# Deformable attention gathered by ramps and row differences, with the queries along the columns

## The chip, the cores and the metric

The kernel runs on one NeuronCore of one Trainium2 chip. The metric is the device time of one launch in microseconds (us). Five engines run their own instruction streams and meet at semaphores: TensorE (PE; its weight loads are shown as PEld), VectorE (DVE), ScalarE (ACT), GpSimd (POOL) and SyncE (SP), which starts the DMAs.

## The reference

32 sequences of 128 tokens by 128 channels pass six blocks, each followed by a residual and a layer norm: causal self-attention with ALiBi, cross-attention to 77 context rows, a mixture of 8 experts, linear attention, **deformable cross-attention**, and a squared-ReLU layer followed by a spiking rule. The change is in the fifth. With 16 heads of 8 channels and 5 sample points each, it computes:

```
K, V, Qp = ctx @ Wk.T + bk, ctx @ Wv.T + bv, x @ Wq.T + bq        # 77 rows of K and V per sequence
off = Qp @ Woff.T + boff                                          # 80 = 16 heads x 5 points
loc = mod(ramp5 + off + token, length - 1)
ix  = (((loc / 76) * 2 - 1 + 1) * 77 - 1) / 2
x0  = floor(ix); w1 = ix - x0; w0 = 1 - w1
sk  = 0.5 * (w0 * K[x0] + w1 * K[x0 + 1])                         # rows outside 0..76 count as zero
sv  = 0.5 * (w0 * V[x0] + w1 * V[x0 + 1])
out = (softmax_5(Qp/sqrt(8) . sk) @ sv) @ Wo.T + bo
```

So for each token, head and point a row of K and V is read at a fractional place, between two rows of a table of 77.

## The kernel before, in words

**Groups and halves.** The 32 sequences are 8 groups of B = 4 (T = 512 tokens). A group goes through an x half (blocks 1 to 3) and a y half (blocks 4 to 6). `run` issues, on every engine, first the x half of group 0, then a loop of 7 in which the x half of group i+1 and the y half of group i are interleaved, then the y half of the last group alone. The order is one list, ORDER, made by `schedule()`: the x steps are load, prep1, the 22 steps ("a1", i) of self-attention, kv2 and prep2, the 22 steps ("a2", i) of cross-attention, gates, and the steps ("m", i) of the experts; the table `after` there says which y steps follow which x step. Each engine issues its part of every step in this order and waits only where a semaphore says so. PSUM has eight banks; `plan_products` gives each product its bank, and `Banks` counts the turns: TensorE waits until a bank is emptied before it writes it.

**The deformable block (y half).** q5 projects the queries twice, once with channels on partitions (q5T, for the offsets) and once with tokens on partitions (q5). Four steps `place` on DVE work out ix in f32 for 80 points per token; the last one floors it, forms the weights w0 and w1 (w01), and writes into uu, per point, u = x0 - 38 and u squared. The step uT transposes uu. `table` (x half, during the experts) makes for each sequence a table `tab` of 96 rows, in which row r holds rows r-1 and r of K and V side by side (4E = 32 columns per head), split into three bf16 parts that add up to the f32 value.

**The heads.** The step ("head", h), 17 of them, does for head h and points n = 0..4:
- `spread` on TensorE: a matmul of `pick` (96x96, f16) with uT (512 columns) writes 2*key*u - u*u for all 96 keys and 512 tokens into bank 4 or 5, in turn;
- the hit tile: relu(that + 1 - key*key), which is 1 where key = x0 and 0 elsewhere, in bf16, on ACT (line 780), or for one point in five of heads 2 to 14 on DVE (line 1277);
- `gather` for the head before: with the hit tile as the stationary operand (96x128) and `tab` as the moving one (32 columns), three matmuls per sequence and point add the three parts up: 12 small matmuls behind each `spread`. Tokens come out on partitions;
- `weight` on DVE (line 1183) multiplies the two gathered rows by w0 and w1; POOL (line 890) adds them into kvs.

Every four heads `score` and `mix` on DVE multiply by the queries, reduce, take the softmax over 5 points (Exp on ACT) and sum the values into o5. c5T transposes o5, y5 projects it, norm5 follows. Heads 0 and 1 are in the step kv2, heads 2 to 15 among the a2 steps, head 16 after xT2; the scores and mixes run between a2 step 4 and m step 1; c5T is at m 3, h6 at m 7, y6 at m 8 and the output at m 13.

## Time and profile before

The median of three runs is 2114.15 us (2110.02 to 2116.19). The profile is one further execution; its own time is the span.

| | before |
|---|---|
| median of three runs | 2114.15 us |
| span of the profiled execution | 2111.3 us |
| PE busy, matmul / weight load | 1788.0 us (85%) / 1325.9 us (63%) |
| DVE busy | 1474.8 us (70%) |
| ACT busy | 1008.4 us (48%) |
| POOL busy | 574.8 us (27%) |
| mean clock granted to TensorE | 0.915 of full speed |

Busy time counts an engine's instructions. Matmuls are pipelined, so a row of matmuls is best read by the distance between starts, not by the mean of one. In the profile an f32 matmul that isn't a transpose appears as two matmul records and two weight loads. "Idle before" is how long an engine stood before an instruction, and the name behind the arrow is what ended it.

### The profile page before, as it was taken

What the parts mean: (1) busy time and instruction counts of PE and PEld (TensorE: products, weight loads), DVE (VectorE), ACT (ScalarE), POOL (GpSimd) and SP (SyncE); (2) the same over time, 40 slices, a digit from 0 to 9 for tenths busy, and PEclk for the clock granted to TensorE, in tenths of its full rate; (3) what the DMA queues carried; (4) which work ended last, traced back from release to release, by engine and by line L of the source; (5) the groups of instructions that cost most, each with busy time, mean ns of one, the idle gap of its engine ahead of it and who ended that gap; (6) DMA issues with size and microseconds to landing.
All of it is one profiled execution on the core that took longest, in us unless ns stands there. A gap on an engine that the chain in (4) does not pass through costs nothing. (4 is left out here: it accounts for less than half of the span.)

```text
span 2111.3 us, 46167 instructions
## 1 busy us (share of the span) xinstructions
PE 1788.0 (85%) x16160; PEld 1325.9 (63%) x16160; DVE 1474.8 (70%) x3791; ACT 1008.4 (48%) x1911; POOL 574.8 (27%) x817
## 2 busy tenths in 40 slices
PE   7889789987989879898898978898798987988593
PEld 4656667665766667666575666766576756766352
DVE  4545857678677777669676696767777786766565
ACT  4433466435663456524564346634475345642261
POOL 7203432033410633006220243204341062300020
PEclk9889989999999989999899999999899998999655
DMA  6000000000000000000000000000000000000000
GB/s 200 1 1 1 1 2 2 1 15 1 2 2 1 15 1 2 2 15 1 2 2 1 15 1 2 2 1 15 1 3 2 6 11 2 2 2 6 1 2 5
DMA packets 14696, 18.43 MB, mean 9 GB/s; under 512 B 1001, under 2 KB 11657, under 8 KB 14057
## 3 DMA queue, kind: packets, MB, share of 16 engines
q1 hardware_dynamic: 14440, 15.14, 2.4%
q8 instruction: 147, 2.41, 0.5%
q14 instruction: 109, 0.88, 0.1%
HBM read 13.04 MB, written 2.10 MB: 7 GB/s over the span
## 5 line engine op out<-in xcount | busy, mean ns | idle before, releaser
L780 ACT ACTIVATE hit<-ps,keys 96x512 bf16<-96x512 f32 x536 | 344.6, 680 | 117.5 <-PE ps L448 107.1
L843 POOL TENSOR_TENSOR KM<-kT,early 128x512 f32<-128x512 f32 (+1 forms) x256 | 222.9, 881 | 602.3 <-ACT kT L728 579.7
L448 PEld LDWEIGHTS ps<-tab,hit 96*128 96x128 bf16 x7680 | 298.3, 101 | 93.8 <-issue 35.6
L448 PE MATMUL ps<-uT,pick 96*96 96x512 f16 x640 | 289.7, 455 | 34.3 <-ACT hit L780 24.9
L890 POOL TENSOR_TENSOR scratch<-scratch 128x160 f32<-128x160 f32 x256 | 142.9, 559 | 637.8 <-DVE scratch L1183 637.8
L448 PE MATMUL ps<-pt,VM 96*128 96x128 f32 (+1 forms) x2048 | 289.2, 289 | 9.7 <-ACT pv L717 7.7
L448 PE MATMUL ps<-tab,hit 96*128 96x32 bf16 x7680 | 296.4, 180 | 0.0
L448 PEld LDWEIGHTS ps<-pt,VM 96*128 96x128 f32 (+1 forms) x2048 | 265.6, 203 | 16.6 <-ACT pv L717 12.6
L448 PE MATMUL ps<-xT,w_fc 128*128 128x512 f32 x512 | 241.4, 610 | 25.6 <-ACT hT L752 25.6
L752 ACT ACTIVATE hT<-ps 128x512 f32<-128x512 f32 x256 | 151.2, 597 | 233.2 <-PE ps L448 233.0
L448 PE MATMUL ps<-KM,qT 128*128 128x308 f32 (+1 forms) x512 | 232.2, 544 | 34.5 <-DVE Pq L982 10.9
L448 PEld LDWEIGHTS ps<-w_proj,hT 128*128 128x128 f32 x2048 | 235.9, 192 | 16.3 <-issue 16.3
L1183 DVE TENSOR_TENSOR scratch<-ps,w 128x320 f32<-128x320 f32 x256 | 124.5, 489 | 173.3 <-PE ps L448 173.1
L448 PE MATMUL ps<-w_proj,hT 128*128 128x128 f32 x2048 | 237.8, 275 | 0.0
L701 ACT ACTIVATE Pq<-Pq 128x512 f32<-128x512 f32 (+1 forms) x256 | 139.4, 545 | 180.7 <-POOL Pq L870 160.3
L492 PEld LDWEIGHTS ps<-early,Pq 128*77 128x77 f32 (+1 forms) x1024 | 125.4, 147 | 137.5 <-ACT pt L690 50.6
L492 PE MATMUL ps<-early,Pq 128*77 128x128 f32 (+1 forms) x1024 | 164.1, 284 | 52.9 <-ACT pt L690 39.9
L690 ACT COPY pt<-ps 128x512 f32<-128x512 f32 (+1 forms) x256 | 148.3, 579 | 113.0 <-PE ps L492 110.5
L448 PEld LDWEIGHTS ps<-xT,w_fc 128*128 128x128 f32 x512 | 86.7, 193 | 141.6 <-ACT hT L752 101.9
L870 POOL TENSOR_TENSOR Pq<-Pq,mx 128x512 f32<-128x512 f32 x128 | 138.9, 1085 | 133.4 <-DVE mx L978 133.2
L1083 DVE SCALAR_TENSOR_TENSOR xb<-ps,gw,xb 128x128 f32<-128x128 f32 x224 | 63.1, 344 | 91.1 <-PE ps L448 89.7
L448 PEld LDWEIGHTS ps<-KM,qT 128*128 128x128 f32 x512 | 81.8, 195 | 71.1 <-issue 24.7
(164 smaller groups left out, 2376.7 us busy)
## 6 DMA issues: line engine op xcount, KB each, us to landing
xin<-in_x_dram SPq DMA_DIRECT2D x8, 256.0 KB, 3.7
w_fc<-in_L_ffn_fc_w_dram SPq DMA_DIRECT2D x1, 2048.0 KB, 24.9
out_dram<-xs SPq DMA_DIRECT2D x16, 128.0 KB, 2.5
late<-in_late_dram SPq DMA_DIRECT2D x1, 1453.0 KB, 12.8
ctxin<-in_ctx_dram SPq DMA_DIRECT2D x8, 154.0 KB
hT<-in_mask_BxS_if_dram SPq DMA_DIRECT2D x1, 1232.0 KB, 13.2
bias<-in_c_bias_dram SPq DMA_DIRECT2D x1, 1024.0 KB, 9.7
pick<-in_c_pick_dram SPq DMA_DIRECT2D x1, 720.0 KB, 20.3
```

Of the source, the lines that this page charges most:

```text
L448: return pe.matmul(o, lhsT, rhs, start=start, stop=stop)
L492: m = pe.transpose(ap(("PT", s, k))[0:nk, n * P:(n + 1) * P], Pq[:, k % 4, n, 0:nk], ident[:, :])
L690: act.copy(dst, ap(name) if src is None else src).then_inc(em(name), 1)
L701: act.activation(Pq[:, k % 4, :, 0:nk], Pq[:, k % 4, :, 0:nk], ACT.Exp).then_inc(probs.sem, 1)
L752: act.activation(hT[:, e % 2, c, :], ap(name), ACT.Gelu).then_inc(em(name), 1)
L780: act.activation(hit[:, j % NHIT, :], ap(("hit", j))[0:NKP, :], ACT.Relu, bias=hitbias[:, :]).then_inc(em(("hit", j)), 1)
L843: pool.tensor_tensor(KM[:, i % 4, :, 0:nk], spread_rows(kT[:, b * nk:(b + 1) * nk], HC), headmask[:, c * HC:(c + 1) * HC].unsqueeze(2).bro ...
L870: pool.tensor_tensor(Pq[:, k % 4, :, :], Pq[:, k % 4, :, :], mx[:, k % 4, :].unsqueeze(2).broadcast_to([P, HC, P]), ALU.subtract)\
L890: pool.tensor_tensor(kvs[:, h % HH, 2 * p:2 * p + 2, :, :].rearrange("q b n e -> q (b n) e"), gwt[:, k % 4, :, :, 0, :].rearrange("q b n e ...
L1083: m = dve.scalar_tensor_tensor(out=ys[:, b, :], in0=ap(name)[:, b * P:(b + 1) * P], scalar=gw[:, b, e:e + 1], in1=(ys if e else xs)[:, b, ...
L1183: dve.tensor_tensor(gwt[:, k % 4, :, :, :, :].rearrange("q t n s e -> q t (n s) e"), src, bc(w, 2 * E), ALU.mult).then_inc(em(name), 1)
```

## The change

**A ramp in the place of a hit.** For a table of 78 rows, the place ix (clipped to -2..78) gives for row r the ramp clip(ix + 1 - r, 0, 1): 1 for rows wholly passed, 0 for rows not reached, the fraction at one row. If the table holds the differences of neighbouring rows (`steps`), the sum over r of ramp times difference is the interpolated row; the product w0*row + w1*next row and its weighting go away. The place is split in three bf16 parts (uu); `pick` adds them and 1 - r in one matmul, with a row of ones in uT.

**The queries along the columns.** In `gather` the stationary operand is now a block of `steps` (78 rows by 32 columns, f32: one head and three of zeros around it) and the moving one a ramp tile of 78x128, f32. The output is 32 partitions (four heads, of which the zeros leave the others alone) by 128 tokens, and four passes r = 0..3 add up to all 128 channels. Keys go to bank 6, values to bank 7.

**The fetches.** The step ("head", h) becomes ("fetch", k), k = 0..21: `gather` for fetch k-2 (32 f32 matmuls), then four `spread` matmuls for fetch k, whose four tiles use banks 4, 5, 4, 5. Tile 0 of each is clipped by DVE in one operation; tiles 1 to 3 are taken by ACT with Relu and then clipped in place by POOL (min 1). Fetches 0 and 1 are in kv2, fetch k at a2 step k-1. Every four fetches one point n is complete: DVE multiplies the keys by qT2 (prod5), ACT copies the values (sv).

**Scores and shares.** `soft` (after xT2) makes the scores of all heads with 20 matmuls of prod5 with headmask, multiplies them by 0 times ix and adds (so that a place that isn't finite stays so), and does one softmax over everything. `share` (m 0) transposes the shares, widens them to 128 channels by five matmuls with the new constant `widen`, and multiplies them with the values. y5 (m 1) adds the five points up in the projection, with 20 matmuls. q5, scale5, the scores, mixes and c5T are gone; norm5 and all behind it, up to the output, stand three m steps earlier. `table` has two operations per sequence in the place of six.

```diff
-    for j in range(HS):
-        banks.product(("hit", j), 4 + j % 2)
-    for h in range(H):
-        for p in range(2):
-            banks.product(("G", h, p), 6 + p)
+    for j in range(HS):
+        banks.product(("place", j), 4 + j % 2)
+    for n in range(NS):
+        banks.product(("keys", n), 6)
+        banks.product(("values", n), 7)
...
-        ("a1", 18): [("place", 3)], ("a1", 20): ["uT"], "kv2": [("head", 0), ("head", 1)], ("a2", 1): [("head", 2)],
...
+        ("a1", 18): [("place", 3)], ("a1", 20): ["uT"], "kv2": [("fetch", 0), ("fetch", 1)],
+        "xT2": ["soft"], ("m", 0): ["share"], ("m", 1): ["y5", "norm5"], ("m", 2): ["norm5b"], ("m", 3): ["xT5"],
+        ("m", 5): ["h6"], ("m", 6): ["square", "y6", ("spikes", 0), ("spikes", 1)], ("m", 7): [("spikes", 2)],
+        ("m", 8): [("spikes", 3)], ("m", 9): [("spikes", 4)], ("m", 10): ["out"],
     }
+    for k in range(2, FETCH + LAG):
+        after[("a2", k - 1)] = [("fetch", k)]
...
-        tab = sb("tab", [NKP, B, 3, H, 4 * E], BF16)
+        steps = sb("steps", [NR, B, 2 * H * 4 * E])
+        uT = sb("uT", [NPART + 1, 2, T], BF16)
+        ramps = sb("ramps", [NR, RINGS, T])
...
+            def gather(g, k):
+                n, r = divmod(k, 4)
+                for kv, name in ((0, ("keys", n)), (1, ("values", n))):
+                    if r == 0:
+                        pe.wait_ge(em(name), bank_free(g, name))
+                    for b in range(B):
+                        for t in range(4):
+                            at = kv * 4 * D + (4 * t + r) * 4 * E
+                            m = mm(ap(name)[4 * E * t:4 * E * (t + 1), b * P:(b + 1) * P], steps[:, b, at:at + 4 * E],
+                                   ramps[:, (4 * k + t) % RINGS, b * P:(b + 1) * P], start=(b == 0 and r == 0),
+                                   stop=(r == 3), shared=True)
+                    if r == 3:
+                        m.then_inc(wr(name), 1)
...
+                    if k >= LAG:
+                        first_tile = ("place", 4 * (k - LAG))
+                        pe.wait_ge(em(first_tile), product_read(g, first_tile))
+                        pe.wait_ge(ramp_p.sem, ramp_p.at(g, 3 * (k - LAG + 1)))
+                        gather(g, k - LAG)
+                    if k < FETCH:
+                        for t in range(4):
+                            spread(g, 4 * k + t)
...
+                elif step == "soft":
+                    by_head = ap("scores5")[:, 0:B * HS].rearrange("p (b h n) -> p b n h", b=B, n=NS)
+                    for b in range(B):
+                        for n in range(NS):
+                            m = mm(by_head[:, b, n, :], prod5[:, n, b * P:(b + 1) * P], headmask[:, :])
...
+                    for b in range(B):
+                        for n in range(NS):
+                            m = mm(ap("y5")[:, b * P:(b + 1) * P], pv5[:, n, b * P:(b + 1) * P], w5_o[:, :],
+                                   start=(n == 0), stop=(n == NS - 1))
...
+                    if k < FETCH:
+                        for t in range(1, 4):
+                            name = ("place", 4 * k + t)
+                            act.wait_ge(wr(name), product_done(g, name))
+                            act.activation(ramps[:, (4 * k + t) % RINGS, :], ap(name)[0:NR, :], ACT.Relu)\
+                                .then_inc(em(name), 1)
...
+                        pool.wait_ge(em(("place", j)), read)
+                        pool.tensor_scalar(ramps[:, j % RINGS, :], ramps[:, j % RINGS, :], 1.0, 0.0, ALU.min, ALU.max)\
+                            .then_inc(ramp_p.sem, 1)
...
+                    if k < FETCH:
+                        name = ("place", 4 * k)
+                        dve.wait_ge(wr(name), product_done(g, name))
+                        dve.tensor_scalar(ramps[:, 4 * k % RINGS, :], ap(name)[0:NR, :], 0.0, 1.0, ALU.max, ALU.min)\
+                           .then_inc(em(name), 1)
```

## Rows read from the trace of the kernel before

**Rows 1.** The page: busy time of the engines, and TensorE's granted clock in slices
```profile
PE 1788.0 (85%) x16160; PEld 1325.9 (63%) x16160; DVE 1474.8 (70%) x3791; ACT 1008.4 (48%) x1911; POOL 574.8 (27%) x817
PEclk9889989999999989999899999999899998999655
```

**Rows 2.** One loop period by stage: stretch, length, busy us per engine, clock, DMA
```profile
1017.50:1029.80 12.30, 10.16 (x88) 5.77 (x88) 5.69 (x29) 7.67 (x13) 3.70 (x9) 0.77 0.00 0
1029.80:1114.20 84.40, 77.82 (x1142) 61.87 (x1142) 61.09 (x141) 57.67 (x112) 26.50 (x45) 0.94 0.01 2
1114.20:1195.80 81.60, 74.17 (x464) 53.30 (x464) 55.30 (x173) 27.65 (x45) 2.06 (x4) 0.97 0.04 10
1195.80:1270.00 74.20, 58.54 (x326) 43.37 (x326) 61.82 (x134) 32.84 (x70) 38.72 (x43) 0.93 0.01 1
```

**Rows 3.** Timeline of PE in a2: start, us, instructions; a head's first set, and what follows the fifth
```profile
1080.58 0.38 PE L448 MATMUL ps<-uT,pick 96*96 96x512 f16 x1
1080.80 0.46 PE L448 MATMUL ps<-tab,hit 96*128 96x32 bf16 x12
...
1083.48 0.77 PE L448 MATMUL ps<-KM,qT 128*128 128x308 f32 x2
```

**Rows 4.** Timeline of PE in stage m: dense f32 matmuls
```profile
1153.30 3.60 PE L448 MATMUL ps<-xT,late 128*128 128x512 f32 x8
1156.73 3.69 PE L448 MATMUL ps<-xT,w_fc 128*128 128x512 f32 x8
...
1163.83 3.74 PE L448 MATMUL ps<-w_proj,hT 128*128 128x128 f32 x32
1167.40 3.69 PE L448 MATMUL ps<-xT,w_fc 128*128 128x512 f32 x8
```

**Rows 5.** Timeline of PE in the prologue of a2: the first head, without gathers
```profile
1019.25 0.60 PE L448 MATMUL ps<-uT,pick 96*96 96x512 f16 x2
1020.67 0.42 PE L448 MATMUL ps<-uT,pick 96*96 96x512 f16 x1 [0.82 <-ACT hit L780]
...
1021.86 0.42 PE L448 MATMUL ps<-uT,pick 96*96 96x512 f16 x1 [0.20 <-ACT hit L780]
...
1025.86 1.09 PE L453 MATMUL ps<-early,xs 128*128 128x128 f32 x4
```

**Rows 6.** Groups by shape on ACT, DVE, POOL: busy us, mean ns of one, idle before
```profile
L780 ACT ACTIVATE hit<-ps,keys 96x512 bf16<-96x512 f32 x536 | 344.6, 680 | 117.5 <-PE ps L448 107.1
...
L1277 DVE TENSOR_SCALAR hit<-ps,keys 96x512 bf16<-96x512 f32 x104 | 76.8, 738 | 1.3
...
L822 POOL TENSOR_TENSOR xb<-xs,rows 128x512 f32<-128x512 f32 x24 | 26.2, 1090 | 103.9 <-DVE xs L960 103.9
...
L1120 DVE TENSOR_TENSOR w<-scratch 128x320 f32<-128x320 f32 x8 | 3.9, 492 | 0.3
...
L806 POOL MEMSET cT<- 128x512 f32 x1 | 0.5, 524 | 0.0
```

**Rows 7.** Timeline of PE at the start of stage m, with its waits
```profile
1116.18 1.81 PE L448 MATMUL ps<-tab,hit 96*128 96x32 bf16 x60
1117.83 2.02 PE L448 MATMUL ps<-w_gate,xT 128*128 128x128 f32 x8
...
1129.81 1.99 PE L448 MATMUL ps<-xT,w_fc 128*128 128x512 f32 x4 [1.60 <-ACT hT L752]
```

**Rows 8.** The last group alone: stretch with busy us and clock; timeline of PE
```profile
1960.00:2030.00 70.00, 45.84 (x570) 29.77 (x571) 38.22 (x98) 28.18 (x43) 9.47 (x16) 0.54 0.00 1
...
2039.77 0.64 PE L448 MATMUL ps<-uT,pick 96*96 96x512 f16 x1
...
2040.57 0.64 PE L448 MATMUL ps<-uT,pick 96*96 96x512 f16 x1
...
2061.75 2.17 PE L448 MATMUL ps<-tab,hit 96*128 96x32 bf16 x72
2070.85 1.11 PE L662 MATMUL ps<-early,o 128*128 128x128 f32 x4 [6.93 <-DVE o L1208]
```

366 lines of the change are left out of this document (158 added, 208 removed), and 3 rows, old and new, of the table after.

## The prediction

> **What bounds the kernel now.** I read the busy shares first, then a table of one loop period by stage, then the instructions of TensorE (PE) in order of time. PE is busy 85% of the span, VectorE (DVE) 70%, ScalarE (ACT) 48%, GpSimd (POOL) 27%, and the clock granted to PE is at 8 or 9 tenths until the last three slices, which have 6, 5 and 5 [rows 1]. One period of the loop, in which the x half of one group and the y half of the group before it are interleaved, takes 252.5 us and falls into four stages [rows 2]: the start of the cross-attention (12.3), its 22 steps a2 (84.4), the experts m (81.6) and the load with a1 (74.2). PE is busy 77.8 of 84.4 us in a2 and 74.2 of 81.6 us in m; no other engine passes 62 there. So in these two stages a microsecond of PE added is a microsecond of time, and one taken from DVE or ACT is worth only the few PE waits that it ends. In a1 PE is busy 58.5 of 74.2 and DVE 61.8: there DVE's chains hold PE up.
>
> The work that the change touches is short in a2: one `pick` matmul and 12 table matmuls follow each other 5 times between 1080.58 and 1083.48 us, 0.58 us for each set, of which the `pick` matmul takes about 0.24 and the 12 table matmuls 0.34, that is 0.028 us each [rows 3]. Such a table matmul streams 32 bf16 columns. An f32 matmul is two records of each kind. In stage m 32 records of 128 columns take 3.57 us (1163.83 to 1167.40, the end of its row less the overlap), 0.112 us a record and 0.224 us a matmul; the 8 records of the four 512-column projections take 3.43 us, 0.86 us a matmul [rows 4].
>
> **The change part by part**, for one period; the last group, which runs alone, comes after.
>
> *The gathers.* 960 table matmuls a group go (12 in each of 80 sets). In their place stand 640 f32 matmuls (20 fetches x 2 x 4 sequences x 4 heads), each with a stationary block of 78x32 and 128 streamed columns, whose output lies in one quarter of the 128 partitions. No row of before has an f32 matmul that fills only a quarter. From above it is bounded by the full-width one, 0.224 us; from below by the pace at which PE takes pairs of records of small matmuls, 0.028 us, for the two pairs that an f32 matmul needs: 0.056, call it 0.06 us. Between ends this far apart I take 0.112 us, one record's length. The reason is in the order of the code: four consecutive matmuls write four different quarters, so the first record of one can run beside the second record of the matmul before it, but that second record uses the same quarter as its own first and has to wait for it, and what stands behind it waits in order. So two run at a time, not four. 640 x 0.112 = 71.7 us, against 38 at 0.06 and 143 at 0.224.
>
> The Trainium skill, "TensorE: Matmul & The Clock Gate", section "Part 3: Packing small matmuls — row/col tiling", says that matmuls start and end strictly in program order; that rule would be the reason for two at a time. "TensorEngine Tiling (Array Packing)", section "Key Properties", has the tiles work independently, which would give the fourfold overlap of the first rival, and it has a change of tiling mode drain the engine. As an estimate of mine by that page, 40 such changes a group at 0.15 us (the end of a last table matmul behind its start, 0.46 less 11 x 0.028, [rows 3]) would be 6 us a group, some 48 in all, and the sum would be 2657.
>
> *Stage a2.* 70 sets of 0.58 us go: -40.6. Added: the gathers, 71.7; 72 `pick` matmuls at 0.24, +17.3; and a wait in each fetch. The four `pick` matmuls of a fetch use two banks, so the third waits until DVE has read the first. With nothing between them this is the idle of 0.82 us before the third `pick` matmul in the prologue [rows 5]; before, 12 table matmuls lay between two of them. 18 x 0.82 = +14.8; what stands behind it on PE is the next attention step. Nothing hides it, as DVE's clip of 512 elements from PSUM (738 ns) is as long as the hit tile was [rows 6]. Of the 6.6 us in which PE idles now in a2 [rows 2] I give back 4. Sum: 71.7 + 17.3 + 14.8 - 40.6 - 4 = +59.2.
>
> POOL clips 60 tiles a group that it did not touch. Its rows bound one from both sides, 0.52 us (a memset of 512 elements) and 1.09 (an add of two such tensors) [rows 6]. I take 0.8, nearer to a copy with one input. Three of them, 2.4 us, fit in a step of over 5 us, even three of 1.09, and the gathers are two fetches behind: no cost. If the cover were gone, each fetch would wait for what POOL is over its step. ACT has 60 tiles instead of 67, at 680 ns [rows 6]: nothing.
>
> *The prologue of a2.* From 1019.25 to 1025.86, 6.6 us, two sets of five run [rows 5]. Now two fetches of four `pick` matmuls without gathers, about 2.2 us each with DVE taking one of four tiles (the ACT-only pace is 2.61 us from the first to the fifth): -2.2.
>
> *Stage m.* The last head's 60 table matmuls go, 1116.18 to 1117.83: -1.65 [rows 7]. `soft` has 20 f32 matmuls that stream 16 columns behind a full 128-column weight load: between 0.056 and 0.224 us; I take 0.16, since the weight load is that of the full one: +3.2. `share` has four transposes in the place of those of c5T (0), and five 512-column matmuls, +4.3 [rows 4]. `y5` has 20 matmuls instead of 4, 16 x 0.224 = +3.6. New waits: `share` for ACT's copy of the transposed shares, about 0.8 (as the 0.82 of [rows 5]), and y5 for DVE's last product, 0.74 (as the clip) + 0.4 for the hand-over less the 0.9 us of a table matmul that runs then, +0.2. The second wait for the Gelu, 1.60 us [rows 7], goes: the five wide matmuls stand before those that waited. Sum: -1.65 + 3.2 + 4.3 + 3.6 + 0.8 + 0.2 - 1.6 = +8.9. The steps h6, y6, spikes and out move three m steps forward with the same instructions, in a stage in which PE is full: 0. SP's output stores move with them, and its one new load of the constant `widen` stands at the start, far ahead of its reader: 0. DVE is rid of the score, mix and weight steps and of most of the tables, but waits for PE already: 0, and 4 at most.
>
> *Stage a1.* The second projection q5 goes, 8 records of 0.112, -0.9 [rows 4]. The last sampling step has 5 DVE operations instead of 8, 3 x 0.49 [rows 6], in the part of a1 where PE waits for DVE: -1.5. Sum -2.4.
>
> Period: 59.2 - 2.2 + 8.9 - 2.4 = +63.5; seven of them +445 (444.5).
>
> *The last group alone.* Here the clock granted to PE is 0.54, its 1.2 GHz level for most of the stretch, and a set of one `pick` and 12 table matmuls takes 0.80 us (2039.77 to 2040.57) [rows 8]: 80 sets, 64 us. The gathers are dense 128-column matmuls, as in stage m with its 0.97 [rows 2], so I take full speed: 71.7 + 80 x 0.24 + 20 x 0.82 = 107, +43. At the lower level it would be up to 90 more. Behind the last gather the row-wise chain of 7 us (2063.9, the end of its last matmuls, to the idle that ends at 2070.85, [rows 8]) becomes product 0.7, soft 3.2, DVE and ACT chain 3.5, transposes and copy 1.3, wide matmuls 4.3 and last product 1.1, 14 us: +7; y5 +3.6; q5 and sampling -3.4. Sum +50. The first group alone has no y half: 0; POOL's memset of the new table buffer ends before its first masked keys are wanted.
>
> Sum against the profiled execution, whose span is 2111.3: 2111 + 445 + 50 = 2606. The median of the three runs is 2.9 above the span, so 2609.
>
> **The rivals.**
> 1. Four quarters run at once, at 0.06 us a matmul. For it speaks that consecutive matmuls go to four quarters; against it, the two records of each. 33.3 us less in each of 7 periods, and some 20 less in the last group, where thinner work keeps the clock low: 2609 - 253 = 2356.
> 2. Nothing overlaps, 0.224 us, as every f32 matmul of this trace: 8 x 71.7 more, 3182. For it: no row shows two matmuls at once. Against it: none of those rows fills a quarter.
> 3. Faster. A quarter-width matmul costs PE as little as today's table matmul, 0.028 us, 17.9 a group, and other work of PE hides the waits in the fetches. Then a2 changes by 17.9 + 17.3 - 40.6 - 4 = -9.4, a period by -5.0, the last group by about -20: 2059. It decides from 0.035 us a matmul down. For it: PE takes small matmuls at that pace [rows 3]. Against it: these stream four times the columns, in f32, and the wait is in order on PE.
> 4. The change does less than it says (the tiles are clipped on a path that never waits, and DVE's relief pays for PE): within 0.3%. There is no stage in which DVE alone is the bound for long enough.
>
> **How the numbers follow.** Forecast 0.37, rival 1 0.33, rival 2 0.17, rival 3 0.08, no change 0.02; 0.03 lies beyond them. A measurement of this kernel tells about 0.3% from no change. Faster 0.08, same 0.02, slower 0.90. The forecast's own range is 2500 to 2720; the three slower cases lie so far apart that 8 in 10 needs all of them: 2290 to 3200.
>
> **What would show it.** In the trace after: the spacing of the 32 gathers of a fetch (3.6 us by the forecast, 1.9 by rival 1, 7.2 by rival 2); before the third `pick` matmul of each fetch an idle of about 0.8 us that DVE's clip ends; POOL's clip near 0.8 us and no PE wait for it; stage m about 9 us longer; DVE some 30 us a period less busy, without gain. The forecast is wrong if the 32 gathers take under 2.5 or over 5 us, or if a stage other than a2 makes most of the difference.

## The result and the profile after

The changed kernel takes 2626.8 us (median of 4 runs, 2625.8 to 2627.2) against 2114.8 us of the kernel before in the same session: a ratio of 1.243, 95% interval 1.241 to 1.246. The forecast was 2609 us. The total came within 18 us of it, but not by its steps: the gathers cost half of what was forecast, and what they left over was filled by stretches at TensorE's half clock, which the forecast had priced at nothing, and by two waits in each period that it did not have.

The page of the changed kernel, busy time and granted clock, against [rows 1]:

```profile
PE 2185.7 (83%) x19312; PEld 1564.3 (60%) x19312; DVE 1224.7 (47%) x3151; ACT 916.9 (35%) x1857; POOL 718.9 (27%) x1041
PEclk9899797987989798996979979799797988888556
```

DVE is 250 us less busy, and the time is 513.7 us longer. PE is 398 us busier, and its clock row, 9 and 8 almost throughout before, now has a 7 or a 6 in each period. The mean granted clock fell from 0.915 to 0.852. It has two levels, full and half, so some 780 of 2625 us passed at half clock, against some 360 of 2111 before. As an estimate from these numbers, the 420 us more are worth at most 210 us of time, if PE's work alone set the pace in them.

One loop period by stage, cut at the same events as [rows 2] (the first PE instruction on oT, ACT's qT, DVE's last step on xs, the input's transposes, oT again). Columns: stretch, length, busy us by engine, clock, DMA:

```profile
1204.10:1218.50 14.40, 10.11 (x26) 5.12 (x26) 6.31 (x29) 4.83 (x9) 5.76 (x12) 0.62 0.00 1
1218.50:1338.60 120.10, 102.35 (x1584) 76.55 (x1584) 39.45 (x89) 51.30 (x111) 44.27 (x74) 0.88 0.01 2
1338.60:1446.76 108.16, 98.58 (x486) 69.65 (x487) 45.62 (x148) 25.14 (x42) 0.00 (x0) 0.85 0.03 7
1446.76:1518.39 71.63, 55.76 (x319) 41.26 (x319) 61.33 (x130) 32.77 (x70) 38.64 (x43) 0.95 0.00 1
```

| stage | before | after | difference | forecast |
|---|---|---|---|---|
| prologue of a2 | 12.3 | 14.4 | +2.1 | -2.2 |
| a2 | 84.4 | 120.1 | +35.7 | +59.2 |
| m | 81.6 | 108.2 | +26.6 | +8.9 |
| a1 | 74.2 | 71.6 | -2.6 | -2.4 |
| period | 252.5 | 314.3 | +61.8 | +63.5 |

The period shown is one of seven, and that of the kernel before is 2 us longer than its mean. From the first `pick` of the first group to that of the last it is 1726.5 us before (266.2 to 1992.7) and 2171.2 after (265.1 to 2436.3), so the seven periods take 444.6 us more, 63.5 each, the forecast's figure. From there to the end it is 118.6 us before and 188.8 after, 70 more, where the forecast has 54 for this part.

Timeline of PE in a2 of the changed kernel, at full clock. Columns: start, us, instruction, and in brackets the idle time before it and what ended it. The first row stands in the middle of a fetch:

```profile
1246.11 0.62 PE L442 MATMUL ps<-uT,pick 121*78 121x512 bf16 x2
1247.30 0.62 PE L442 MATMUL ps<-uT,pick 121*78 121x512 bf16 x2 [0.56 <-DVE ramps L1268]
1247.76 0.69 PE L442 MATMUL ps<-KM,qT 128*128 128x308 f32 x2
...
1248.72 1.06 PE L442 MATMUL ps<-pt,VM 77*128 77x128 f32 x8
1249.71 1.95 PE L442 MATMUL ps<-ramps,steps 78*32 78x128 f32 x64
1251.59 0.62 PE L442 MATMUL ps<-uT,pick 121*78 121x512 bf16 x2
```

The 32 gathers of a fetch (64 records) take 1.88 us from their start to that of what follows, 0.059 us each. The step takes 5.48 us, with an idle of 0.56 before the third `pick`, where DVE's clip is late. The idle is counted from the modelled end of the second `pick`. By the starts the wait costs more: the third `pick` starts 1.19 us behind the first, and two `pick`s with nothing to wait for take 0.46 (1247.30 to 1247.76), which leaves 0.73 us.

The same place at the beginning of a2, on the half clock:

```profile
1221.66 3.64 PE L442 MATMUL ps<-ramps,steps 78*32 78x128 f32 x64
1225.23 1.07 PE L442 MATMUL ps<-uT,pick 121*78 121x512 bf16 x2
...
1221.66:1240.00 18.34, 17.64 (x207) 11.25 (x206) 3.21 (x8) 4.04 (x8) 4.93 (x8) 0.50 0.01 2
```

The last line is the row of a table of stretches: the granted clock is 0.50 of full speed, TensorE's 1.2 GHz level, although PE is busy 17.64 of 18.34 us. Here the same 32 gathers take 3.57 us. The kernel before has half clock at the same two places of a period, around the beginning and the end of a2, but for 10 us each, as these two rows of its stretches show:

```profile
1024.20:1034.40 10.20, 8.58 (x68) 4.68 (x65) 1.94 (x4) 3.89 (x7) 5.84 (x11) 0.50 0.01 2
1109.90:1119.67 9.77, 8.56 (x137) 7.02 (x138) 6.54 (x31) 4.00 (x6) 2.58 (x5) 0.50 0.01 3
```

In the changed kernel the first of these stretches is from 1211 to 1245, 34 us. In place of the second there are two, from 1337 to 1354 and from 1358 to 1371, 31 us together, over `soft`, the gates, the first projections and `widen`.

Timeline of PE at the start of m, against [rows 7]:

```profile
1339.66 1.11 PE L447 MATMUL ps<-early,xs 128*128 128x128 f32 x4 [5.48 <-DVE xs L982]
1340.56 8.55 PE L442 MATMUL ps<-early,hT 128*128 128x16 f32 x40
...
1350.80 3.56 PE L442 MATMUL ps<-xT,w_fc 128*128 128x512 f32 x4
1356.49 2.74 PE L442 MATMUL ps<-xT,w_fc 128*128 128x512 f32 x4 [2.13 <-ACT hT L768]
...
1360.75 8.90 PE L442 MATMUL ps<-uT,widen 80*128 80x512 f32 x10 [0.67 <-ACT uT L706]
1369.45 1.91 PE L442 MATMUL ps<-late,cT 128*78 128x256 f32 x4
1371.15 4.67 PE L442 MATMUL ps<-late,scratch 128*128 128x128 f32 x40
1375.66 2.84 PE L442 MATMUL ps<-xT,w_fc 128*128 128x512 f32 x6
...
1401.94 5.46 PE L442 MATMUL ps<-late,scratch 128*128 128x128 f32 x32 [3.64 <-DVE scratch L1285]
1407.24 3.74 PE L442 MATMUL ps<-w_proj,hT 128*128 128x128 f32 x32
```

Read the starts. `soft` (40 records, 128x16) takes 8.39 us where 3.2 were forecast; `widen` (10 records) 8.70 where 4.3 were; the first projection of the experts (4 records) 3.6, against 1.9 for the same four in the kernel before. All of these run at half clock, the projection for most of its length, behind an idle of 5.48 us before xs. In the kernel before that idle is 1.21 us, as this row of its timeline shows:

```profile
1115.28 1.11 PE L453 MATMUL ps<-early,xs 128*128 128x128 f32 x4 [1.21 <-DVE xs L960]
```

There heads 14 and 15 with their table matmuls stood beside the last attention steps while DVE worked through the norm. Now the fetches are over too early. The gates (8 records) are no slower than before, 1.85 against 1.84 us, as they ran at half clock there too. The row from 1401.94 shows a new wait: 3.64 us for the square ahead of y6. y6 itself takes 5.30 us behind it, against 3.57 before, with the first part at half clock.

And the last group alone, against [rows 8], timeline of PE and a row of stretches:

```profile
2480.99 1.07 PE L442 MATMUL ps<-uT,pick 121*78 121x512 bf16 x2
...
2486.99 1.07 PE L442 MATMUL ps<-uT,pick 121*78 121x512 bf16 x2
...
2556.41 8.72 PE L442 MATMUL ps<-early,hT 128*128 128x16 f32 x40
...
2570.64 8.90 PE L442 MATMUL ps<-uT,widen 80*128 80x512 f32 x10 [0.67 <-ACT uT L706]
...
2445.00:2555.00 110.00, 103.66 (x1272) 64.32 (x1272) 14.90 (x23) 31.95 (x58) 32.35 (x54) 0.50 0.01 2
```

A fetch takes 6.00 us (2480.99 to 2486.99), twenty of them 120 us, with PE busy 94% and the clock at 0.50.

### The profile page after: what moved, and what is told of

It reads as the page before. It is cut to its first block, busy times and chain, and to the rows that moved or that the text cites. A ratio compares the mean times of both kernels' runs of the same rounds, so it can differ in the third digit from the quotient of the medians.

```text
span 2625.0 us, 51915 instructions
## 1 busy us (share of the span) xinstructions
PE 2185.7 (83%) x19312; PEld 1564.3 (60%) x19312; DVE 1224.7 (47%) x3151; ACT 916.9 (35%) x1857; POOL 718.9 (27%) x1041
## 4 chain that ended last, share of the span: by engine, by line
PE 65%; DVE 21%; issue 6%; ACT 4%; POOL 4%; DVEq 0%; DMA 0%; ACTq 0%; SPq 0%; POOLq 0%
PE ps L442 60%; DVE ramps L1268 4%; PE ps L486 3%; DVE scratch L1137 2%; DVE Pq L997 2%; POOL KM L865 1%; POOL Pq L892 1%; DVE rden L1011 1%; PE ps L447 1%; DVE scratch L1253 1%; DVE xs L982 1%; ACT ramps L797 1%; DVE stats L962 1%; DVE nt L977 1%; DVE scratch L1140 1%
## 5 line engine op out<-in xcount | busy, mean ns | idle before, releaser
L914 POOL TENSOR_SCALAR ramps<-ramps 78x512 f32<-78x512 f32 x480 | 287.9, 611 | 696.6 <-ACT ramps L797 696.5
L797 ACT ACTIVATE ramps<-ps 78x512 f32<-78x512 f32 x480 | 267.3, 590 | 502.1 <-PE ps L442 502.1
L1268 DVE TENSOR_SCALAR ramps<-ps 78x512 f32<-78x512 f32 x160 | 109.8, 686 | 598.9 <-PE ps L442 598.9
L442 PE MATMUL ps<-ramps,steps 78*32 78x128 f32 x10240 | 386.6, 314 | 0.0
L442 PEld LDWEIGHTS ps<-ramps,steps 78*32 78x32 f32 x10240 | 326.2, 127 | 53.3 <-issue 27.4
L442 PE MATMUL ps<-uT,pick 121*78 121x512 bf16 x640 | 246.5, 473 | 101.6 <-DVE ramps L1268 98.6
L442 PE MATMUL ps<-pt,VM 77*128 77x128 f32 (+1 forms) x2048 | 282.4, 283 | 4.2 <-ACT pv L733 2.2
L442 PE MATMUL ps<-xT,w_fc 128*128 128x512 f32 x512 | 255.6, 642 | 15.0 <-ACT hT L768 15.0
L442 PEld LDWEIGHTS ps<-pt,VM 77*128 77x128 f32 (+1 forms) x2048 | 259.0, 199 | 9.3 <-ACT pv L733 3.9
L442 PEld LDWEIGHTS ps<-uT,pick 121*78 121x78 f16 x640 | 66.6, 125 | 249.5 <-DVE ramps L1268 190.7
```

Of the source, the lines that this page charges most:

```text
L442: return pe.matmul(o, lhsT, rhs, start=start, stop=stop, skip_group_check=shared)
L797: act.activation(ramps[:, (4 * k + t) % RINGS, :], ap(name)[0:NR, :], ACT.Relu)\
L914: pool.tensor_scalar(ramps[:, j % RINGS, :], ramps[:, j % RINGS, :], 1.0, 0.0, ALU.min, ALU.max)\
L1268: dve.tensor_scalar(ramps[:, 4 * k % RINGS, :], ap(name)[0:NR, :], 0.0, 1.0, ALU.max, ALU.min)\
```

## The experiments

Twelve kernels, in four parts: what a gather costs, what the waits cost, what the other engines' work is worth, and what the clock costs. Unless said otherwise the edit is made in the changed kernel, and the time is to be held against its 2626.8 us. Single runs have no interval.

### What a gather costs

**One quarter in a row.** The 16 matmuls that gather keys (and values) go through one quarter after the other, instead of the four in turn:

```
-                    for b in range(B):
-                        for t in range(4):
+                    for t in range(4):
+                        for b in range(B):
```

> The gathers in another order: the loops over the four heads and the four sequences change places, so that four consecutive matmuls write the same quarter of the partitions. In the changed kernel 32 gathers take 1.88 us at full clock, 0.059 us each. Theory: that is because four quarters run at once; with this order nothing overlaps, a gather costs the 0.224 us of a full-width f32 matmul, 7.2 us a fetch, 106 us more a group and 3400 to 3600 us in all. Rival: a matmul with 32 stationary columns is cheap by itself, whatever stands beside it; then the time stays at 2627 us. Second rival (my forecast's two at a time, had it held): 0.112 us when only a matmul's own records are in the way.

2991.4 us (one run). Two rows of its timeline of PE:

```profile
1403.07 4.33 PE L442 MATMUL ps<-ramps,steps 78*32 78x128 f32 x64
1407.33 0.62 PE L442 MATMUL ps<-uT,pick 121*78 121x512 bf16 x2
```

4.26 us for 32, 0.133 each. The order alone makes the difference to 0.059, so matmuls of different quarters do overlap. But the expected 0.224 was wrong: a quarter-width matmul is already cheaper than a full-width one when nothing runs beside it.

**Two quarters in turn.** Quarters 0 and 1 in turn, then 2 and 3:

```
-                        for t in range(4):
+                    for pair in range(2):
+                        for b, t in [(b, 2 * pair + u) for b in range(B) for u in range(2)]:
```

> The gathers of a fetch write quarters 0 and 1 in turn (16 matmuls) and then 2 and 3 in turn, instead of all four in turn. One quarter in a row takes 0.133 us a matmul, four in turn 0.059. Theory A (matmuls of different quarters overlap up to a floor of about 0.056 us, the pace of two pairs of records): two in turn take 0.133 / 2 = 0.067 us, 2.1 us for 32, and the time is 2627 + 640 x 8 x 0.008 = 2668 us. Theory B (the reason that the prediction gave for two at a time: a matmul's second record waits for its own first and what stands behind it waits in order): with two quarters in turn the wait shows fully, 0.10 to 0.112 us, 3.2 to 3.6 us for 32, and the time is 2850 to 2900 us.

2651.4 us (one run). Two rows of PE's timeline:

```profile
951.66 2.49 PE L442 MATMUL ps<-ramps,steps 78*32 78x128 f32 x64
954.08 0.63 PE L442 MATMUL ps<-uT,pick 121*78 121x512 bf16 x2
```

2.42 us for 32, 0.076 each: near half of 0.133 (theory A) and well below 0.10 (theory B). The full blocking in order that the prediction argued with is not there. From one quarter to two the gain is 1.75 times, to four 2.26 times. At 0.059 the pace is that of two pairs of small records (0.028 each, [rows 3]).

**The full width.** The order of the first run, and a stationary block of 128 columns. What is gathered are then not the reference's values:

```
-    m = mm(ap(name)[4*E*t:4*E*(t+1), b*P:(b+1)*P], steps[:, b, at:at + 4*E], ...
+    m = mm(ap(name)[:, b*P:(b+1)*P], steps[:, b, kv*4*D:kv*4*D + P], ...
```

> As the run in which the quarter is the outer loop, but the stationary block is 128 columns wide instead of 32 and the output fills all 128 partitions; what is gathered is not the reference's values. There a quarter-width f32 matmul took 0.133 us in a row of its like, against 0.224 us of the full-width rows of the kernel before. Theory A (the width of the stationary block makes the difference, as a narrow block loads faster and its records still overlap in part): 32 gathers take 7.2 us, a fetch about 9 us, and the time is 2991 + 160 x 2.9 = 3460 us. Theory B (the full-width rows of before were slow for another reason, such as what fed them): 0.133 us a matmul again, 2980 to 3000 us.

3507.0 us (one run). Three rows of PE's timeline:

```profile
1275.85 1.06 PE L442 MATMUL ps<-pt,VM 77*128 77x128 f32 x8
1276.75 7.31 PE L442 MATMUL ps<-ramps,steps 78*128 78x128 f32 x64
1283.89 0.60 PE L442 MATMUL ps<-uT,pick 121*78 121x512 bf16 x2
```

7.14 us for 32, 0.223 each, with 128 columns streamed in each case. Theory A holds: the width of the stationary block makes 0.133 into 0.223.

The first row shows one thing more. From the start of the eight VM records to that of the gathers it is 0.90 us here and 0.99 in the changed kernel (1248.72 to 1249.71). By the median of 112 such places at full clock, the first gather starts 0.205 us behind the last VM record where the block is 32 columns wide, and 0.112 where it is 128 wide. Behind the last gather the next matmul starts after 0.20 us against 0.11. So each change between full-width and 32-column matmuls costs about 0.09 us, and the 1.88 us above hold one of the two.

| 32 gathers at full clock | us | each |
|---|---|---|
| full width | 7.14 | 0.223 |
| quarter, one at a time | 4.26 | 0.133 |
| quarter, two in turn | 2.42 | 0.076 |
| quarter, four in turn (the change) | 1.88 | 0.059 |

The Trainium skill, "TensorEngine Tiling (Array Packing)", section "Theoretical Speedup", gives up to 4 times for a dimension of at most 32. By these rows the change gets 3.8 times against the full width, of which 1.7 come from the narrow block alone and 2.26 from the overlap.

### What the waits cost

**Two picks ahead of the gathers, two behind.** Of the four `pick` matmuls of a fetch two now stand ahead of its gathers, so that the third finds its bank read. It needs 10 ramp tiles instead of 8; the room comes from three constants and from projections for the gates and the offsets that are 64 and 80 columns wide instead of 128.

```
+                    if k < FETCH:
+                        for t in range(2):
+                            spread(g, 4 * k + t)
                     if k >= LAG: ...gather(g, k - LAG)
                     if k < FETCH:
-                        for t in range(4):
+                        for t in range(2, 4):
```

> In each fetch the first two pick matmuls go ahead of the 32 gathers and the last two behind them, with 10 ramp tiles in the ring in place of 8. To make room, the projections for the gates and the offsets write 64 and 80 columns a sequence in place of 128, and a mask constant is kept once. Theory: the idle of 0.56 us before the third pick matmul of each fetch (waiting for VectorE's clip, 0.35 us at the lower clock) goes, since 1.88 us of gathers cover it: some 10 us in each of 7 periods, 7 us in the last group, 6 us from the narrower projections; 2540 to 2550 us. Rival: the wait moves, to the fourth pick matmul or to GpSimd's clip, and less than 20 us is won: 2605 to 2627 us.

2457.1 us (2455.3 to 2459.8), ratio to before 1.164 (1.159 to 1.170): 170 us gone instead of 77 to 87. A step of a2, on PE:

```profile
1167.10 0.60 PE L442 MATMUL ps<-uT,pick 121*78 121x512 bf16 x2
1167.63 1.95 PE L442 MATMUL ps<-ramps,steps 78*32 78x128 f32 x64
1169.51 0.62 PE L442 MATMUL ps<-uT,pick 121*78 121x512 bf16 x2
...
1171.82 0.60 PE L442 MATMUL ps<-uT,pick 121*78 121x512 bf16 x2
```

The step is 4.72 us instead of 5.48, with no idle in it: the 0.76 us are the wait as counted by the starts, not the 0.56 of its idle. PE's waits for DVE's ramps sum up to 24.0 us instead of 98.6. In 14 steady steps that is 11 us a period, about as expected. The rest comes from two places. At the beginning of a2 the interval between DVE's clips of the second and the third fetch is 9.2 us instead of 12.9, and the next three take 11.5 to 14 us instead of 20.7, as the clock comes back earlier. At the start of m, from the transposes of xs to the third pair of projections, it is 31.2 to 31.5 us instead of 36.0: `widen` runs at full clock there, 4.4 us instead of 8.7, though the edit does not touch it and the idle before xs is 5.48 us as before. The mean period is 290.6 us instead of 314.1, and of the 171.5 us between the two spans 169 lie ahead of the last group's first fetch. In the last group it gained nothing in a fetch (5.96 us): there the clock stays at half, and ACT ends the wait.

**The last fetches behind a2.** The fetches 17 and 18 issue `pick`s as before, but the two last gather blocks move behind the last attention step, into the idle before xs.

```
-        after[("a2", k - 1)] = [("fetch", k)]
+        after.setdefault(("a2", k - 1 if k < FETCH else LAST), []).append(("fetch", k))
```

> The last two fetches, which hold only gathers, move from a2 steps 19 and 20 behind step 21, in front of the transposes that wait for the second layer norm. Theory: TensorE stands idle there for 5.48 us in each period (1.21 in the kernel before, where head 15 lay there), and two blocks of 1.88 us fill 3.8 of it; less some 0.7 us in which the scores now wait for VectorE's last product. 22 us over 7 periods, 2605 us. Rival: the product waits behind the layer norm on VectorE and the score matmuls behind it, so nothing is won: 2620 to 2630 us.

2577.9 us (2576.6 to 2583.6), ratio 1.221 (1.215 to 1.227): 49 us gone, twice the 22 expected. Timeline of PE:

```profile
1312.80 7.06 PE L442 MATMUL ps<-ramps,steps 78*32 78x128 f32 x128
1319.79 1.12 PE L447 MATMUL ps<-early,xs 128*128 128x128 f32 x4
...
1339.77 4.56 PE L442 MATMUL ps<-uT,widen 80*128 80x512 f32 x10 [0.72 <-ACT uT L706]
...
1349.68 3.69 PE L442 MATMUL ps<-xT,w_fc 128*128 128x512 f32 x8
```

The idle before xs is gone, but the two blocks now run at half clock, 7.0 us instead of 3.8, so the filling itself is worth next to nothing. From the transposes of xs to the third pair of projections it is 29.9 us (1319.79 to 1349.68), against 36.0 in the changed kernel (1339.66 to 1375.66). It is so in five of the seven periods, and their rows are the same instructions at the other clock: `widen` 4.4 instead of 8.7. In the sixth it is 31.3 us. In the first it is 37.1, with `widen` at 8.7, but there the beginning of a2 is 7 us shorter. Seven times 6.1 would be 43, as much as lies between the two spans (2625.0 and 2581.8).

**soft in four matmuls.** The scores of points 1 to 4 are left out:

```
-                        for n in range(NS):
-                            m = mm(by_head[:, b, n, :], prod5[:, n, b * P:(b + 1) * P], headmask[:, :])
+                        m = mm(by_head[:, b, :, :], prod5[:, 0, b * P:(b + 1) * P],
+                               headmask[:, :].unsqueeze(1).broadcast_to([P, NS, H]))
```

> The step soft multiplies by headmask in 4 matmuls of 80 streamed columns instead of 20 of 16; the scores of point 0 are used for all five points, so the sums of points 1 to 4 are left out. In the changed kernel the 40 records of soft take 8.4 us a group at half clock (0.42 us a matmul), where the prediction had 3.2 us. Theory (the count of matmuls, each behind a full 128-column weight load, is what soft costs): 4 matmuls take about 1.7 us, so 6.7 us a group go, 8 groups, 2626.8 - 54 = 2573 us. Rival (the time is DVE's handing over of the products, and PE only waits inside its row of matmuls): the matmuls get longer gaps and the time stays within 10 us of 2627.

2571.9 us (2570.3 to 2572.2), ratio 1.218 (1.215 to 1.221), as the theory has it. `soft` takes 1.63 us (1014.03 to 1015.66) instead of 8.39. A matmul of 80 columns takes 0.41 us here and one of 16 takes 0.42: it is paid by the matmul, not by the columns that it streams.

### What the other engines' work is worth

**POOL's clip on 8 columns.** The upper clip of the other 504 columns is left out:

```
-    pool.tensor_scalar(ramps[:, j % RINGS, :], ramps[:, j % RINGS, :], 1.0, 0.0, ALU.min, ALU.max)
+    pool.tensor_scalar(ramps[:, j % RINGS, 0:8], ramps[:, j % RINGS, 0:8], 1.0, 0.0, ALU.min, ALU.max)
```

> POOL's clip of a ramp tile covers 8 of its 512 columns; the upper clip of the others is left out. POOL's row in the changed kernel is 611 ns for each clip. Theory (POOL's clips lie wholly beside other work, since the gathers are two fetches behind and PE's waits for POOL's ramps sum up to 2.1 us): 2620 to 2630 us, no change. Rival (POOL's clips or the port that it shares with DVE lengthen DVE's clip and so the wait before each third pick): DVE's clip shorter than 686 ns and the waits of 0.56 us shorter, 160 fetches by up to 0.3 us, down to 2580 us.

2541.1 us (2538.2 to 2564.2), ratio 1.207 (1.200 to 1.213). Neither theory has this: no change was expected by the one, and at most 47 us by shorter waits for DVE by the other. POOL is 196 us less busy, but DVE's clip is 686 ns as before, PE's waits for DVE's ramps are 101.3 us (98.6), and the steady step is 5.5 us as before. What changed are three intervals between DVE's clips of successive fetches at the beginning of a2. They are 5.1, 4.1 and 4.6 us in six of the seven groups that the loop's fetches run in, and 7.0, 7.0 and 6.9 in the fourth, as in all seven of the changed kernel (the last of the three is 6.6 to 6.8 there). PE's timeline in a group of the first kind:

```profile
880.25 3.64 PE L442 MATMUL ps<-ramps,steps 78*32 78x128 f32 x64
...
886.11 1.21 PE L442 MATMUL ps<-KM,qT 128*128 128x308 f32 x2
887.25 1.95 PE L442 MATMUL ps<-ramps,steps 78*32 78x128 f32 x64
...
887.25:945.00 57.75, 50.84 (x873) 38.99 (x873) 19.80 (x38) 28.99 (x64) 13.99 (x45) 1.00 0.01 2
```

From 880.25 to 886.11 and on to the next gathers the instructions are the same as those from 1221.66 in the changed kernel, with the same times and the same waits (the third `pick` waits 0.35 us in both). Then the clock is full here and stays at half there for two more fetches and the most of a third. The stretch from xs to the third projections is also 29.9 us instead of 36.0. Together that is 13 us: six periods are shorter by 13 to 14 us (300.4 instead of 314.1) and one by 7, and their sum is the 88 us between the two spans. So POOL's 611 ns cost nothing by their own length. Why the clock comes back earlier in this kernel is open. Ahead of these rows PE's wait before the third `pick` of the first fetch is 0.4 us shorter than in the changed kernel, but that does not decide it: in the second and the fourth group of this run the wait is 2.54 and 2.58 us and the rows up to the rise agree within 0.1 us, and only the second has the clock early.

**The kernel before, with DVE relieved.** Three of the four quarters of heads copy the first one's scores and sums, so theirs are left out:

```
-CHAIN = (91, 113)
+CHAIN = (91, 92)
+                if q:   # score: only the shift that starts the Exp
+                    dve.tensor_tensor(sc5[:, 1, :, :], sc5[:, 0, :, :], ...); return
+                if q:   # mix: a copy of the first quarter
+                    dve.tensor_copy(o5[:, :, q * HQ * E:...], o5[:, :, 0:HQ * E]); return
```

> The kernel before, with DVE's score and mix done for the first of the four quarters of heads only; the other three copy its results, so their scores and sums are left out. That takes away some 16 us of DVE's work a group and nothing of PE's. Theory (in a2 and m PE is the bound, and DVE's relief is worth only PE's few waits for it, at most 2 us a period and some 5 in the last group, which runs alone): 2090 to 2114 us. Rival (DVE's busy time counts, and its relief in the changed kernel paid back some of PE's added time): about 16 us a group, 1990 us.

2109.6 us against 2111.4 of the kernel before in the same session, ratio 0.995 (0.991 to 0.999). DVE is 111 us less busy (1364.2 instead of 1474.8). The time moves by 2 us between the medians, at most 18 by the interval. The theory holds: of 111 us of DVE's relief next to nothing reaches the time. That the 250 us of the change did no more is argued from this, not measured.

### What the clock costs

**A wide matmul in each fetch of the last group.** One f32 matmul of 512 columns whose output nobody reads:

```
+                if isinstance(g[0], int) and g[1] == G - 1 and j % 4 == 0:
+                    mm(ap(name)[:, :], ident[:, :], qT2[:, :])
```

> In the last group alone each fetch gets one more matmul ahead of its first pick matmul: 128x128 by 512 columns, f32, whose result is overwritten. There a fetch of the changed kernel takes 6.0 us at the lower clock (1.2 GHz). Theory: the granted clock is low there because the fetches keep the array only partly busy; with the wide matmul it is granted at full, and a fetch takes 1.88 + 4 x 0.24 + 0.56 + 0.86 = 4.3 us: 34 us less, 2593 us. Rival: the clock stays where it is; then each wide matmul costs 1.7 us and the time is 34 us longer, 2661 us.

2595.9 us (2593.7 to 2601.3), ratio 1.231 (1.225 to 1.236). Timeline of PE in the last group:

```profile
2446.51 1.12 PE L442 MATMUL ps<-qT,early 128*128 128x512 f32 x2
...
2449.19 1.95 PE L442 MATMUL ps<-ramps,steps 78*32 78x128 f32 x64
2451.07 1.12 PE L442 MATMUL ps<-qT,early 128*128 128x512 f32 x2
```

A fetch is 4.56 us with the added matmul in it, against 6.00 without: PE does more and is done sooner, as it runs at the full clock (1.00 from 2440 to 2528). The time falls by 31, where 20 x 1.44 = 29 comes from the rows. That the added matmul brings the clock back is shown; what it is in the fetches that keeps it down is not.

**The three edits together.**

```
split picks + late fetches + wide matmul in the last group
```

> Three earlier edits together in the changed kernel: two pick matmuls of the next fetch ahead of the gathers and two behind them (alone -170 us), one wide matmul in each fetch of the last group (alone -31), and the fetches 17 and 18 moved to the end of a2 (alone -49). Theory (they act in different places: the a2 steps, the last group, the wait before xs): the sum holds, 2627 - 170 - 31 - 49 = 2377 us. Rival (the clock in the last group needs the wide matmul less, or the moved fetches find the clock at half anyway, so that gains overlap): 2377 to 2430. In neither case is it faster than the kernel before.

2449.7 us (2448.0 to 2452.0), ratio 1.159 (1.152 to 1.165). Both ranges were missed, by 73 and by 20 us. The last group keeps its gain: from its first clip to the end it is 153 us, against 186 in the run with the split picks alone. The seven periods before it lose: 26 us more than with the split picks alone. The stretch from xs to the third projections shows it: 37.2 us here, 31.5 in a period of the split picks. The late fetches fill the idle and run at half clock for most of their length (5.9 us for two blocks), and this time the clock does not come back before `widen` (8.7 us). So what the late fetches gained alone was a gain of clock and none of the filling, and the edit is worth nothing or less where that gain doesn't come.

**Six wide matmuls in the idle before xs,** on top of the split picks and the wide matmul in the last group:

```
+                    pe.wait_ge(em(("xT", 2)), bank_free(g, ("xT", 2)))
+                    for _ in range(6):
+                        mm(ap(("xT", 2)), ident[:, :], xT[:, :])
                     pe.wait_ge(ln_ready.sem, ln_ready.at(g, 2))
```

> The split picks and the wide matmul in the last group (without the moved fetches), and in addition six 512-column f32 matmuls ahead of the transposes of xs at the end of a2, whose result nobody reads. In the run with the split picks alone PE is idle there for 5.48 us in each of the 7 loop periods, and behind it soft (8.55 us), the gates (1.95) and the first projections run at the granted 1.2 GHz. Without the filler the two edits come to 2457 - 33 = 2424 us. Theory (it is the idle that makes the clock fall, and the half clock behind it is a cost of its own): soft takes 4.3 us, the gates 1.0, the four-record projections 1.8, about 8 us a period less what PE then waits for ACT and DVE, 3 to 8 us, 7 periods, 2370 to 2403 us, with 5 us of PE work added. Rival (what follows is bound by DVE and ACT, or the clock falls all the same): 2415 to 2430 us.

2404.9 us (2393.3 to 2409.0), ratio 1.138 (1.132 to 1.144). That is between the two theories, whose ranges end at 2403 and begin at 2415. Timeline of PE:

```profile
945.08 5.32 PE L442 MATMUL ps<-xT,early 128*128 128x512 f32 x12
950.65 0.66 PE L447 MATMUL ps<-early,xs 128*128 128x128 f32 x4 [0.25 <-DVE xs L990]
951.14 5.41 PE L442 MATMUL ps<-early,hT 128*128 128x16 f32 x40
956.39 1.95 PE L442 MATMUL ps<-w_gate,xT 128*128 128x64 f32 x8
```

5.3 us of added PE work cost nothing, and `soft` takes 5.25 us instead of 8.4. The gain is some 19 us, held against 2424, which is a sum of two edits' gains and was not run by itself. But the clock falls all the same, within `soft`, with no idle ahead of it; the gates behind it are at half clock. The idle before xs is a part of the cause and not the whole. This run does not tell whether it falls for what `soft` itself is or for what lies further back.

**Three more in the prologue,** between the second and the third `pick` of the first fetch, on top of that:

```
+                    if k == 0 and not (isinstance(g[0], int) and g[1] == G - 1):
+                        for _ in range(3):
+                            mm(ap(("keys", 0)), ident[:, :], qT2[:, :])
```

> As the run with the filler ahead of xs, and three more 512-column f32 matmuls in the prologue of a2, between the second and the third pick matmul of the first fetch, where PE is idle for 2.64 us in the run with the split picks alone (DVE is at the norm's chain) and where the granted clock falls. Theory (the clock then stays up): the prologue, the projection, the first scores and the first two gathers, which run at half clock there for 10 to 16 us, lose 4 to 8 us a period, 28 to 56 us below the run with one filler. Rival (the idles of 2.7, 2.1, 0.75 and 0.87 us around it are enough to make it fall): within 10 us of the run with one filler.

2376.4 us (2363.4 to 2385.9), ratio 1.125 (1.118 to 1.132): 28.5 us less, the lower end of what the theory had. The added matmuls in PE's timeline:

```profile
843.26 2.74 PE L442 MATMUL ps<-qT,early 128*128 128x512 f32 x6
```

In six of the seven loop groups the intervals behind the clip of the second fetch are 7.3 to 7.5, 4.1 to 4.2 and 3.8 us, where they were 9.2, 6.2 and 3.5 in most groups of the run with one filler, about 3.5 us a period. From one group's first clip to the next it is 279.7 to 279.9 us in four of six cases; in the first two, 289.0 and 286.8, `widen` is at half clock again. With the split picks, which give 170 us of it, and with idle time filled by work that computes nothing, the change is 250 us cheaper than as it stands, and still 12.5% slower than the kernel before (its ratio). No version here beats that one.

## Why the prediction was right in its sum and wrong in its steps

By its own test ("wrong if the 32 gathers take under 2.5 or over 5 us") its case failed: they take 1.88. The direction, the place (PE's own work is the bound, DVE's relief pays next to nothing) and the range held. The sum held by luck, that of the seven periods (444.6 us for 445) above all, because errors of opposite sign nearly cancel.

*The gathers: mis-sized.* The forecast took 0.112 us, from an argument that a second record blocks those behind it. The lower bound, two pairs of small records at 0.028, was about what PE does (0.059). 20 x 1.88 = 37.6 us instead of 71.7, 34 a period too much, 8 x 34 = 272 in all were every fetch at full clock. The pace of 0.059 is that of the first rival. In the last group, at half clock, the 32 gathers take 3.57 us, and that this is the forecast's 3.58 is chance. The two runs on the order and the one on the width show what the argument had wrong: one quarter alone is 0.133, not 0.224, and two in turn are 0.076, not 0.112.

*Overlap, order and the change of mode.* The rows have four quarters overlap 2.26 times. That sides with "Tiles operate independently" in the Trainium skill, "TensorEngine Tiling (Array Packing)", section "Key Properties", against the reading that I gave to program order in the Trainium skill, "TensorE: Matmul & The Clock Gate", section "Part 3: Packing small matmuls — row/col tiling". That order may hold all the same: the ends of matmuls are modelled in the profile, so no run here can show it, and overlap doesn't need it broken. For a change of mode the prediction had an estimate of 0.15 us, 6 us a group. It is seen in the starts, though no idle is marked: about 0.09 us for each change (0.205 less 0.112 on the way in), 3.7 us for 40. The rows agree so far with what the Trainium skill, "TensorEngine Tiling (Array Packing)", section "Key Properties", says, that a change of tiling mode drains the engine. No run separates such a drain from another price of a narrow block next to a wide one.

*The clock: left out in the loop, wrong in the last group.* This is the term that the forecast put at nothing. It expected full speed in the last group, as "dense 128-column matmuls". It is at 0.50 there with PE 94% busy, and with one wide matmul in each fetch it is full: 1.44 us a fetch were lost. "Dense" was no reason for full speed. In the loop it fell at the same two places as in the kernel before, in the prologue and at the end of a2, and stayed down for longer.

- a2: +35.7 instead of +59.2. The 34 of the gathers come off; the wait in a fetch costs 0.73 us by the starts instead of 0.82 (18 x 0.09 = 2 off); to it come 2 for the changes into the gathers (18 x 0.09), 6.9 us for three fetches at half clock (20.7 instead of the 13.8 of the run with the short clip) and 4.3 of idle before xs (5.48 less 1.21). That gives 36.
- m: +26.6 instead of +8.9. `soft` 8.4 instead of 3.2 and `widen` 8.7 instead of 4.3 make 9.6 of it. In the first group of the run with both fillers `soft` runs at full clock and takes 4.46 us, 0.22 a matmul, the full-width price: so of its 5.2 us, 1.3 are the price that was taken at 0.16, and 3.9 the clock. The first projections of the experts at half clock make 2.4 (1.7 and 0.7). The wait of 3.64 us for the square ahead of y6 was not forecast: the steps h6 and y6 moved forward at "0", but now PE reaches y6 before DVE has the square. With the 1.7 us that y6 itself is longer behind it, this makes 17.4 of the 17.7 that were missing; `y5` (+3.6) was right. By the run with `soft` in four matmuls its 6.8 us are confirmed as a cost on the path, 54.9 us in all.
- The prologue: +2.1 instead of -2.2. Six of its eight `pick`s run at half clock, after a wait of 2.95 us for DVE, which is at the norm's chain; the forecast had 0.82 there.
- The last group: from its first `pick` to the end +70, where the forecast has +54 (+43, +7 and +3.6). Up to the end of the last gather it is 120 us for the 107 of the forecast, but also 71 in the kernel before for the 64 that was taken. Behind it come +21 for +11, as `soft`, `widen` and `y5` are at half clock (8.7, 8.9, 7.55).

*Right.* a1 (-2.6 for -2.4). The idle before each third `pick`, ended by DVE's clip: its place was right, and by the starts (0.73 for 0.82) nearly its size. The run with the split picks shows that taking it away moves the clock elsewhere too. POOL's clip (611 ns within the bounds of 0.52 to 1.09) lies beside other work. No time for DVE's 250 us, which the run that relieves DVE in the kernel before supports from the other side.

*The first rival,* 2356 us, had the right pace of a gather and the wrong total: it kept the forecast's prices for m and for the clock. That the last run takes 2376 us does not confirm it, as there the wait before the third `pick` is gone too, which this rival had in its sum.

## What to carry to other kernels

- Before the work of an engine is moved to PE, ask which engine ends the period. Here DVE lost 250 us of work and the time grew by 514, as PE, the bound, got 398 us more.
- Price a small matmul by its number before its columns: a score product cost the same with 16 streamed columns as with 80 (0.42 and 0.41 us at half clock). For outputs that fill a quarter, let consecutive ones go to different quarters: 0.059 us against 0.133, by the order of two loops.
- A wait on PE can cost more than its own length, by what runs at half clock behind it. Count a wait by the starts around it: an idle of 0.56 us was 0.73 to 0.76 of time. Read the granted clock next to each idle of some microseconds, and expect that small edits elsewhere (as POOL's) move the time by 3% through the clock alone, so compare the same instructions' durations before the time is put down to the edit.

## What the runs showed of the hardware that was not expected

- PE can be 94% busy and stay at a granted clock of 0.50 for 110 us (the last group's `pick`s and gathers). One f32 matmul of 512 columns in each 4.56 us brought it to full.
- The same instructions with the same waits ran behind each other at 0.50 in one group and at 1.00 in another of the same run, that with the short clip on POOL (intervals of 7.0 and 4.1 us). What decides there stays open.
- An f32 matmul with 128 streamed columns takes 0.223 us with a stationary block 128 columns wide and 0.133 with one of 32.
- A change between full-width matmuls and ones with a 32-column block costs about 0.09 us, each way (0.205 against 0.112 us from start to start), with no idle marked in the timeline.
